# Graph layer with a scatter-add on one core: two indirect scatters in flight instead of three

**Profile.** How to read it: one execution, slowest core, us unless ns; L and a number is a source line. 1 busy time by engine, 2 the same in 40 slices (tenths; PEclk the granted TensorE clock), 3 DMA queues, 4 the chain that set the end, 5 groups by cost and what they waited for, 6 DMA issues and landing times.

```text
span 763.3 us, 14504 instructions
## 1 busy us (share of the span) xinstructions
PE 571.1 (75%) x3649; PEld 423.2 (55%) x3649; DVE 571.8 (75%) x2566; ACT 481.1 (63%) x1154; POOL 612.8 (80%) x651
## 2 busy tenths in 40 slices
PE   2999999999999999999999999999999200000000
PEld 2878787878878878878655566556556200000000
DVE  7999999999999999999799999999999200000001
ACT  4788988988889889888677777777777000000000
POOL 4788888888888888888388888888888888888883
PEclk9999999999999999999999999999999655555555
DMA  8689889889898898895566666667666433443341
GB/s 311 233 322 327 315 327 329 322 317 330 325 329 316 325 333 320 319 326 218 190 104 113 114 124 117 112 123 120 111 114 114 63 34 35 36 36 34 34 36 17
DMA packets 79307, 147.41 MB, mean 193 GB/s; under 512 B 9623, under 2 KB 60492, under 8 KB 66990
## 3 DMA queue, kind: packets, MB, share of 16 engines
q1 hardware_dynamic: 44574, 121.26, 45.1%
q0 software_dynamic: 34704, 25.85, 24.3%
HBM read 69.67 MB, written 77.40 MB: 193 GB/s over the span
## 4 chain that ended last, share of the span: by engine, by line
PE 51%; DVE 18%; POOL 16%; issue 10%; DMA 2%; DVEq 1%; ACT 1%; SPq 0%; POOLq 0%
PE ps L446 24%; POOL out_dram L390 16%; PE ps L438 15%; DVE eqs L877 8%; PE ps L448 8%; DVE stat L860 3%; PE ps L514 1%; DVE xs L903 1%; PE ps L498 1%; DMA out_dram<-xdst,sidx 1%; DVE stat L785 1%; PE ps L455 1%; DVEq L860 1%; DVE chain L736 1%; DMA xs<-x_dram 0%
## 5 line engine op out<-in xcount | busy, mean ns | idle before, releaser
L390 POOL DMA_INDIRECT out_dram<-xdst,sidx x196 | 305.8, 1560 | 71.0 <-issue 54.2
L593 ACT ACTIVATE hn<-xs,chain 128x128 f32<-128x128 f32 x539 | 232.0, 487 | 1.2 <-DVE chain L772 1.2
L355 POOL DMA_INDIRECT xdst<-x_dram,dst_i x196 | 191.3, 976 | 32.4 <-issue 32.4
L446 PE MATMUL ps<-lw_sb,hT 128*128 128x128 f32 x1568 | 211.9, 278 | 0.0
L446 PEld LDWEIGHTS ps<-lw_sb,hT 128*128 128x128 f32 x1568 | 191.2, 192 | 3.5 <-issue 1.0
L785 DVE BATCH_NORM_STATS2 stat<-xs 128x6 f32<-128x128 f32 x784 | 177.8, 274 | 1.6 <-DMA xs<-x_dram 1.6
L780 DVE TENSOR_TENSOR xs<-ps,xs 128x512 f32<-128x512 f32 x196 | 134.8, 688 | 16.4 <-PE ps L448 6.3
L438 PE MATMUL ps<-ident,hn 128*128 128x128 f32 x784 | 130.0, 289 | 13.7 <-POOL hn L349 12.7
L349 POOL TENSOR_SCALAR hn<-xs,chain 128x128 f32<-128x128 f32 x245 | 110.2, 455 | 33.4 <-DVE chain L772 27.7
L877 DVE SCALAR_TENSOR_TENSOR eqs<-ps,srcg,before 128x384 bf16<-128x384 f32 x196 | 116.7, 607 | 0.0
L438 PEld LDWEIGHTS ps<-ident,hn 128*128 128x128 f32 x784 | 83.2, 142 | 58.7 <-issue 45.3
(11 more groups left out here) (103 smaller groups left out, 523.1 us busy)
## 6 DMA issues: line engine op xcount, KB each, us to landing
xs<-x_dram SPq DMA_DIRECT2D x48, 1024.0 KB, 7.0
out_dram<-xs SPq DMA_DIRECT2D x48, 1024.0 KB, 4.9
y_dram<-xdst SPq DMA_DIRECT2D x49, 256.0 KB, 2.7
xs<-attr_t_dram SPq DMA_DIRECT2D x49, 100.0 KB
xdst<-x_dram,dst_i POOLq DMA_INDIRECT x196, 4.5
out_dram<-xdst,sidx POOLq DMA_INDIRECT x196
xs<-x_dram SPq DMA_DIRECT2D x2, 512.0 KB, 4.1
out_dram<-xs SPq DMA_DIRECT2D x4, 256.0 KB, 3.3
```

The lines of the kernel that those rows point to most:

```text
L355: nc.gpsimd.indirect_dma_start(xdst[:, t, :], None, x, bass.IndirectOffsetOnAxis(ap=dst_i[:, t:t + 1], axis=0)).then_inc(gathered_early if ...
L390: nc.gpsimd.indirect_dma_start(out, bass.IndirectOffsetOnAxis(ap=sidx[:, t:t + 1], axis=0), xdst[:, t, :], None, compute_op=ALU.add).then_ ...
L446: nc.tensor.matmul(ps[:, QUADS + q, k * P:(k + 1) * P], hT[:, q, k * P:(k + 1) * P], lw_sb[:, :], start=(k == 0), stop=False, skip_group_c ...
L593: last = nc.scalar.activation(hn[:, q, k, :], xs[:, s, t, :], ACT.Identity, bias=chain[:, s, 7, t:t + 1], scale=chain[:, s, 6, t:t + 1])
```

**Starting point.**

| | value |
|---|---|
| median of 3 runs | 765.78 us |
| the profiled execution's own time | 765.01 us |
| its span | 763.3 us |
| GpSimd (POOL) busy | 612.8 us, 80% |
| VectorE (DVE) busy | 571.8 us, 75% |
| TensorE (PE) busy | 571.1 us, 75% |
| ScalarE (ACT) busy | 481.1 us, 63% |
| busy in 480 to 560 us: PE, DVE, ACT, POOL | 75.49, 78.55, 61.31, 66.90 us |
| busy in 640 to 680 us: PE, DVE, ACT, POOL | 0, 0, 0, 33.53 us |
| granted TensorE clock in 480 to 560 us, and in 640 to 680 us | 1.00, 0.50 |
| share of the DMA engines in the same two stretches | 0.69, 0.40 |
| first and last of the 196 scatters start at | 381.85 us, 745.46 us |

**Reference program.**

```python
# x: [100000, 128] f32; src (sorted by dst), dst: [25000]; edge_attr: [25000, 50]
h = jnp.maximum(_layernorm(x, axis=-1), 0.0)
# _L0_gnn_ref(h, edge_index = stack([src, dst]), ...)
W = relu(edge_attr @ mlp_w1 + mlp_b1) @ mlp_w2 + mlp_b2
messages = W * h[dst]
agg = segment_sum(messages, src, num_segments=h.shape[0])
out = x + (h + agg) @ lin_w + lin_b
```

**Modification.**

`IN_FLIGHT` goes from 3 to 2. Nothing else in the text differs, but these places take their size from it:

```diff
-IN_FLIGHT = 3
+IN_FLIGHT = 2
```

**Outcome.** Change in run time: +3.5%.

The changed kernel takes 792.02 us (median of 4 runs, 790.78 to 792.88), the kernel before 765.73 us beside it (765.03 to 765.87). The ratio is 1.0346, with a 95% interval of 1.0331 to 1.0361: slower by 26.3 us. The profiled execution has a span of 789.1 us, where it was 763.3 us.

What follows compares the result with a forecast made beforehand. GpSimd's scatters were taken as the bound: 4.1 us of landing and waking over two in flight gives a 2.05 us pace, 0.19 us more for each of 194 scatters, +36 us, or 802 us; 8 in 10 between 775 and 828 us.

Steps and rivals of the forecast that it cites:

- GpSimd sets the pace, and the wait is what counts: From 382 to 747 us GpSimd alone paces with 196 scatters, one every 1.86 us; waiting on t-2 adds 36 us.
- 3.3 + 0.8 = 4.1 us are needed: At every scatter, landing plus waking exceeds the 3.73 us left by two in flight: 0.19 us more for each of 194.
- 0.8 us of waking: On GpSimd, delay from the releasing event to the next start, read as 0.82 and 0.87 us at two places.
- The rival that the prediction named: At the scatters, waking mostly hides under 0.30 us of issue, nothing is lost: 765.5 us; chance of the same 0.11.
- the transfers of the edge stage: Stores of y share the DMA engines until about 600 us and may delay landings further; held by the range's upper end.
- the upper end: Top of the forecast range, 828 us, meant to hold later landings from stores of y.
- the narrower search lies off the path: On VectorE, 128x256 instead of 128x384 brings the first scatter forward by well under a microsecond.

Runs made afterwards that it cites:

- the wide search: The changed kernel's wait for the scatter two places back, with the search again covering two preceding tiles (128x384 compares), against the kernel before: 805.57 us, ratio 1.0509.

**Why the prediction was right, and where it was not.**

In what follows a landing is the end of a scatter's transfer, the head is the first scatter of a group of four, and the loss is what the scatters take beyond 1.865 us each.

**The main cause.** The kernel is slower by 26.3 us because GpSimd, which sets the pace with one scatter of 128 rows every 1.865 us, now has to wait for the landing of the scatter two places back. A landing takes 3.3 us late in the kernel, when the other engines are done, the pace leaves 3.73 us, and that is just too little in two cases. First, at the head of a group of four: the head waits for three semaphores, the landing is then waited for in a separate sequencer instruction, and the scatter starts 0.80 us after the landing instead of 0.27 us. 3.3 + 0.8 = 4.1 us, so each head is late by 0.37 us. Second, in the first 190 us of the scatters, while groups are still made and each group's transfers meet them: landings reach 4.5 us. Of 25.7 us lost between the scatters, 16.9 fall on the first 100, 1.2 on the next 12, 7.6 on the last 84. With only 8 of the 49 heads waiting for rows and indices, the last 84 lost 0.3 us, the first 100 still 15.7, and the kernel took 781.18 us. With the transfers taken out of the early part as well (stores of y moved behind the last group, each load of edge attributes from the fifth group on cut to 512 bytes), the first 100 lost 3.4 us instead of 15.7; the kernel took 783.53 us, in one run, since the stores now stood in the way later.

**Right: GpSimd sets the pace, and the wait is what counts.** Its idle time ahead of the scatters rose by 25.5 us, and the time by 26.3.

**Right as arithmetic, wrong in its reach: "3.3 + 0.8 = 4.1 us are needed", for each of 194 scatters.** The forecast added the 3.3 us from a scatter's start to its landing and 0.8 us of waking. This gave a pace of 2.05 us and +36 us. The 3.3 us held (median 3.3 in the last 84), and so did the 0.8 us, but only where a scatter has several waits. I had taken the 0.8 us from the first scatter, which waits for many semaphores, and from the repair scatter at the end, which has two waits, and gave it to all. With three waits at every scatter the late pace was 2.07 us, as forecast for all; with the change as it is, three of four start 0.27 us after the landing and need 3.3 + 0.27 = 3.57 us, less than 3.73. The rival that the prediction named, that a landing at 3.3 us is in time because the waking is mostly hidden in the 0.30 us of issue, is thus true of three scatters in four in the late part. The late part cost 7.6 us where the forecast's 0.19 us each would be 16 us for 84.

The Trainium skill, page "Perfetto Trace Analysis", section "Identifying Dependency Chains", says that an instruction that waits on several engines may have EventSemaphore instructions put ahead of it with additional waits. The trace agrees: 48 such instructions at the line of the wait, 43 ns each, one for each group head but the first, 194 with three waits at every scatter, and 7 where only 8 heads waited for rows and indices. The same page of the Trainium skill, section "DMA Instruction — SWDGE (GPSIMD)", has such a DMA wait for its semaphores in a queue ahead of the engine, while the sequencer reads on. The 0.27 us beside the 0.80 us fit this, if one wait goes with the scatter and a further one holds it back in the sequencer. No run here shows the queue itself.

**Mis-sized: the transfers of the edge stage.** They stood in the prediction only as a reason for the upper end. They account for most of the early loss: landings of up to 4.5 us, and 12.3 us of the 15.7 that were left with waits at 8 heads. Their cost has a form that I had not seen. Four scatters take 7.46 us if nothing is late, a group takes 4.06 us to make; where landings are delayed by a group's transfers the scatters fall into step with two groups, 8.1 us. That this holds is shown by the length of a group: with groups of 4.47 us (the wide search) four scatters took 8.9 us, with groups of 4.33 us (the narrow search, and two unused reads of statistics on VectorE) 8.5 to 8.7 us, with 4.06 us 8.1 us. The order in time says the same: in the changed kernel the head of group n started 0.8 to 2.2 us after VectorE began the indices of group 2n, for n from 0 to 23. The step has a limit. With the waits for rows and indices at every scatter, groups took 4.06 us as well, but four scatters took 8.7 to 8.8 us, and that distance grew from 1.0 to 16.8 us: four scatters at 2.05 us need 8.2 us, more than two groups. With the stores of y moved out of the early part it stayed at 8.1 us, so the step does not need them; with the loads of the attributes gone too, and waits at 8 heads alone, four scatters took 7.5 to 7.7 us while the other engines were just as busy. That the loads alone would hold the step is likely and was not run by itself, and why it settles at two groups, and not in between, is not shown.

**Wrong: "the narrower search lies off the path".** It did before, when three scatters in flight left 5.6 us for a landing and the scatters lost nothing. With two in flight the length of a group sets the pace of the early scatters. (The forecast also took a group of the kernel before for 4.1 us long; over 30 groups it was 4.46 us.) The wait alone, with the search of two tiles kept, took 805.57 us, 40 us more than before; the narrow search brought 13.5 us back. That it does so mainly by shortening the group, 4.47 to 4.06 us, is shown by the narrow search with groups lengthened to 4.33 us: 801.61 us.

So that the forecast of 802 us came near 792 us is in part luck, since errors offset. The 0.8 us given to every scatter was too much: at 0.37 us for each of 48 heads, the quiet landings give 18 us by my estimate, not 36. The early transfers, which the sum left out, added the rest of the 25.7 us that were lost.

**What to carry to other kernels.**

Before a depth of in-flight DMAs is cut, compare (depth x pace) with landing plus waking, and do it for each kind of instruction: one that waits for several semaphores wakes later (0.80 us here) than one with a single wait (0.27 us). Waits that are long satisfied can still cost if a late one stands beside them (816.87 us with them at every scatter, 792.02 at the heads), so one wait that covers many groups, set where it is surely satisfied, was worth 11 us here at the same depth. And once the slack is gone, work on other engines that was off the path can set the pace through its transfers, so a saving there has to be valued again: the narrow search was worth 13.5 us here.

**What the runs showed of the hardware.**

- From the landing to the start of the scatter that waited for it: 0.27 us with one wait, 0.80 us with three, on GpSimd's queue (medians in the changed kernel; one head took 1.52 us).
- An indirect scatter of 128 rows of 512 bytes with an add lands 3.2 to 3.5 us after its start at 600 to 650 us, and up to 5.6 us after it where 256 KB stores are bunched.
- A chain of scatters fell into step with the groups whose transfers ran beside it: four scatters took 8.1, 8.5 to 8.7 and 8.9 us with groups of 4.06, 4.33 and 4.47 us. Where four scatters needed 8.2 us by themselves and two groups took 8.12, they did not (8.7 to 8.8 us).
